# Routing and fetched rows of a mixture-of-experts layer: row parts on VectorE, the inversion a step later, the high part of fetched rows a step earlier

**Profile.** The page is one execution under the profiler, slowest core; times in us unless marked ns, Lnnn a source line. Parts: engine busy times, 40 slices in busy tenths (PEclk is TensorE's granted clock), DMA queues, the critical chain, the costliest instruction groups (busy, mean ns, idle before and its releaser), DMA issues.

```text
span 145.5 us, 2960 instructions
## 1 busy us (share of the span) xinstructions
PE 126.6 (87%) x1053; PEld 97.0 (67%) x1053; DVE 104.5 (72%) x224; ACT 92.2 (63%) x173; POOL 96.3 (66%) x139
## 2 busy tenths in 40 slices
PE   6876779759999989999959989999999999999930
PEld 2345557648777767876757867878787877878710
DVE  1469886969999667739884896686565665758583
ACT  4254525324254388759925978787978879778950
POOL 8648999987788784260186777789947465572360
PEclk9999999999999999999987999999999999999996
DMA  4995002454223231112003223345001000000913
GB/s 114 243 344 177 0 7 89 135 145 125 55 94 105 82 103 46 36 41 72 0 0 90 50 48 52 51 50 27 0 0 50 18 17 25 8 9 15 271 47 99
DMA packets 15789, 10.69 MB, mean 73 GB/s; under 512 B 1456, under 2 KB 14384, under 8 KB 15776
## 3 DMA queue, kind: packets, MB, share of 16 engines
q1 hardware_dynamic: 14464, 8.67, 20.8%
q0 software_dynamic: 1024, 1.49, 6.9%
q10 hardware_dynamic: 288, 0.37, 1.0%
HBM read 7.39 MB, written 3.74 MB: 76 GB/s over the span
## 4 chain that ended last, share of the span: by engine, by line
PE 36%; POOL 21%; DVE 18%; issue 8%; DMA 3%; ACT 3%; POOLq 0%; DVEq 0%; SPq 0%
PE score L1046 6%; PE score L1048 5%; PE score L1047 5%; PE bank L1048 4%; PE bank L1046 4%; POOL w_lo L473 4%; PE bank L1047 4%; DVE shifted L770 3%; DVE h_lo L812 2%; PE bank L1285 2%; POOL shifted L553 2%; POOL xrow L488 2%; POOL w_hi L470 2%; DMA shifted<-mixed_rows 2%; DVE mx L759 2%
## 5 line engine op out<-in xcount | busy, mean ns | idle before, releaser
L812 DVE TENSOR_TENSOR h_lo<-score,h_hi 128x512 fp32r<-128x512 f32 x48 | 32.7, 687 | 19.0 <-ACT h_hi L629 18.7
L622 ACT ACTIVATE score<-score,pb 128x512 f32<-128x512 f32 x48 | 31.8, 662 | 13.7 <-PE score L1048 12.4
L608 ACT ACTIVATE probs<-bank 128x512 f32<-128x512 f32 x24 | 13.5, 596 | 23.6 <-PE bank L1117 23.6
L629 ACT ACTIVATE h_hi<-score 128x512 fp32r<-128x512 f32 x45 | 26.9, 598 | 1.4
L540 POOL DMA_INDIRECT mixed_rows<-xn,row_of x16 | 15.9, 992 | 10.1 <-DVE xn L973 6.4
L473 POOL TENSOR_TENSOR w_lo<-w_raw,w_hi 128x512 fp32r<-128x512 f32 x16 | 20.5, 1283 | 1.3
L1046 PE MATMUL bank<-h_hi,w_lo 128*128 128x512 f32 x48 | 19.5, 407 | 0.0
L1048 PE MATMUL bank<-h_hi,w_hi 128*128 128x512 f32 x48 | 19.1, 399 | 0.0
L1047 PE MATMUL bank<-h_lo,w_hi 128*128 128x512 f32 x48 | 19.0, 396 | 0.0
L1046 PE MATMUL score<-x_hi,w_lo 128*128 128x512 f32 x32 | 14.4, 451 | 0.0
L1117 PE MATMUL bank<-cst,shifted 128*128 128x128 f32 x96 | 13.5, 277 | 0.7 <-ACT probs L608 0.7
(11 more groups left out here) (165 smaller groups left out, 259.7 us busy)
## 6 DMA issues: line engine op xcount, KB each, us to landing
w_raw<-in_w SPq DMA_DIRECT2D x16, 256.0 KB, 2.9
x_rows<-xrow SPq DMA_DIRECT2D x17, 64.0 KB, 1.6
mixed_rows<-y_sb SPq DMA_DIRECT2D x4, 256.0 KB, 5.2
shifted<-mixed_rows SPq DMA_DIRECT2D x4, 256.0 KB, 3.7
X<-in_x SPq DMA_DIRECT2D x2, 256.0 KB, 4.3
mixed_rows<-xn,row_of POOLq DMA_INDIRECT x16, 2.2
out<-X SPq DMA_DIRECT2D x1, 256.0 KB, 2.3
out<-X SPq DMA_DIRECT2D x2, 128.0 KB, 1.8
```

Of the source, the lines that this page charges most:

```text
L622: nc.scalar.activation(score[:, r, :], score[:, r, :], ACT.Gelu, bias=B("b1")[:, at:at + 1]).then_inc(gelu_done, 1)
L629: nc.scalar.activation(h_hi[:, r, :], score[:, r, :], ACT.Copy).then_inc(h_hi_done, 1)
L812: nc.vector.tensor_tensor(h_lo[:, r, :], score[:, r, :], h_hi[:, r, :].bitcast(f32), ALU.subtract).then_inc(h_done, 1)
```

**Starting point.**

- median of 3 runs: 147.89 us (146.83 to 147.91)
- the profiled execution's own time: 147.54 us
- its span in the trace: 145.5 us
- TensorE busy (PE): 126.6 us, 87%
- VectorE busy (DVE): 104.5 us, 72%
- GpSimd busy (POOL): 96.3 us, 66%
- ScalarE busy (ACT): 92.2 us, 63%
- chain that ended last, by engine: PE 36%, POOL 21%, DVE 18%, issue 8%, DMA 3%, ACT 3%

**Task.**

```python
T = b * s; C = 2 * K * T // e                 # 1024 tokens, 512 slots per expert
logits = xt @ Wg;  gates = softmax(logits)
idx1 = argmax(gates);  idx2 = argmax(logits without idx1)
w1 = gate1 / denom;  w2 = gate2 / denom
pos1 = position of the token among the first choices of its expert
pos2 = the same for second choices, behind all first choices
xe = zeros((e, C, d)).at[idx1, pos1].add(xt * keep1[:, None])
xe = xe.at[idx2, pos2].add(xt * keep2[:, None])
h = gelu(einsum('ecd,edf->ecf', xe, W1) + b1, approximate=False)
ye = einsum('ecf,efd->ecd', h, W2) + b2
out = ye[idx1, pos1] * (w1 * keep1) + ye[idx2, pos2] * (w2 * keep2)
```

**Change tried.** The row parts of the token number move from GpSimd to VectorE. The comparison that makes the spots leaves `chunks_of_choices` for a step of its own (`mods_of_choices`, step 9), so that the low part of step 9 runs between them. TensorE inverts after the down product of step 9, not 8. ScalarE makes the high part of fetched rows after the hidden chunk of step n + 2, not n + 3, n being the step after which they are turned. VectorE casts `h_hi` itself at the first chunk of each unit from unit 6 on, where it did so at the last chunk of each unit from unit 8 on, without the last step. On GpSimd the split of `w1` of expert 5 goes ahead of `norm2(7)`.

```diff
-        CHOICE_AT, SECOND_AT, SPOTS_AT, CHUNKS_AT, ROWS_AT, ROOT_AT, GATES_AT, KEPT_AT = 5, 6, 7, 8, 11, 12, 13, 14
-        TANH_AT, SQUARE_AT, PLACE_AT, INVERT_AT = 11, 13, 6, 8
+        CHOICE_AT, SECOND_AT, SPOTS_AT, CHUNKS_AT, MODS_AT, ROWS_AT, ROOT_AT, GATES_AT, KEPT_AT = \
+            5, 6, 7, 8, 9, 11, 12, 13, 14
+        TANH_AT, SQUARE_AT, PLACE_AT, INVERT_AT = 11, 13, 6, 9
...
-        DVE_HIGH, DVE_HIGHS_FROM = HCH - 1, 8
+        DVE_HIGH, DVE_HIGHS_FROM = 0, 6
...
-        XE_HIGH_AT = {n + 3: m for n, m in XE_TURN_AT.items()}
+        XE_HIGH_AT = {n + 2: m for n, m in XE_TURN_AT.items()}
         XE_LOW_AT = {n + 3: m for n, m in XE_TURN_AT.items()}
...
+        def by_dve(n):
+
+            return n % HCH == DVE_HIGH and n >= HCH * DVE_HIGHS_FROM
+
+        def dve_highs(n):
+
+            return sum(map(by_dve, range(n + 1)))
...
             split_w2(4)
             norm2(5)
             norm2(6)
+            split_w1(5)
             norm2(7)
-            split_w1(5)
-
-            pool.wait_ge(chunks_done, 1)
-            flat3 = "p j n e -> p (j n e)"
-            nc.gpsimd.tensor_scalar(row_parts[:, 0].rearrange(flat3), in_chunk[:].rearrange(flat3), token[:, 0:1], 1.0,
-                                    ALU.mult, ALU.mult).then_inc(parts_done, 1)
-
             split_w2(5)
...
-                if c == DVE_HIGH and HCH * DVE_HIGHS_FROM <= n < STEPS - 1:
+                if by_dve(n):
                     return
...
                                         .broadcast_to([P, SLOT_CHUNKS, CHOICES, SPARSE]), ALU.mult)\
                     .then_inc(parts_done, 1)
+                nc.vector.tensor_scalar(row_parts[:, 0].rearrange(flat3), in_chunk[:].rearrange(flat3), token[:, 0:1],
+                                        None, ALU.mult).then_inc(parts_done, 1)
+
+            def mods_of_choices():
+
                 dve.wait_ge(spots_set, 1)
                 nc.vector.tensor_tensor(spot_of, spot[:], r_mod[:].unsqueeze(1).broadcast_to([P, P, CHOICES]),
                                         ALU.is_equal).then_inc(spots_done, 1)
...
-                if n % HCH == DVE_HIGH and HCH * DVE_HIGHS_FROM <= n < STEPS - 1:
+                if by_dve(n):
 
                     dve.wait_ge(gelu_done, n + 1)
                     dve.wait_ge(down_done, n - (RING - 1))
                     nc.vector.tensor_copy(h_hi[:, r, :], score[:, r, :]).then_inc(h_hi_dve_done, 1)
-                    low(r, h_hi_dve_done, m - DVE_HIGHS_FROM + 1)
-                elif n >= HCH * DVE_HIGHS_FROM:
-                    low(r, h_hi_done, n + 1 - (m - DVE_HIGHS_FROM))
+                    low(r, h_hi_dve_done, dve_highs(n))
                 else:
-                    low(r, h_hi_done, n + 1)
+                    low(r, h_hi_done, n + 1 - dve_highs(n))
```

More of the change, by code:

```diff
@@ L407, in _ @@
             link(nc.gpsimd.iota(small_i[:, 0:1], [[0, 1]], base=0, channel_multiplier=1))
-            link(nc.gpsimd.tensor_copy(token[:], small_i[:, 0:1]))
+            nc.gpsimd.tensor_copy(token[:], small_i[:, 0:1]).then_inc(tokens_set, 1)
             pool.wait_ge(consts_set, 1)
@@ L912, in chunks_of_choices @@
                 dve.wait_ge(ends_set, 3)
+                dve.wait_ge(tokens_set, 1)
+                flat3 = "p j n e -> p (j n e)"
                 at = r_pm[:].rearrange("p c (t e) -> p (c t) e", e=EXPERTS)[:, :, SPARSE_EXPERTS[0]:SPARSE_EXPERTS[-1] + 1]
@@ L1013, in _ @@
             routing = {CHOICE_AT: [shift_logits, first_choice], SECOND_AT: [second_choice_a, second_choice_b],
-                       SPOTS_AT: [spots_of_choices], CHUNKS_AT: [chunks_of_choices], ROOT_AT: [root_of_exp],
+                       SPOTS_AT: [spots_of_choices], CHUNKS_AT: [chunks_of_choices], MODS_AT: [mods_of_choices], ROOT_AT: [root_of_exp],
                        ROWS_AT: [rows_of_choices], GATES_AT: [gates_of_choices], KEPT_AT: [gates_within_capacity]}
```

**Outcome.** Slower: a run takes 1.7% more time than it did.

The changed kernel took 149.59 us (median of 4, 149.32 to 150.5) against 147.36 us for the kernel before, run beside it. The ratio is 1.0168 with a 95% interval of 1.0093 to 1.0243: slower by 2.2 us by the medians, 2.5 us by the ratio. The span of the profiled execution grew from 145.5 to 147.8 us.

What follows compares the result with a forecast made beforehand. TensorE's waits in routing and at four sparse units were taken to set the time: 147.9 - 2.4 (routing) + 4.6 (sparse units) = 150.1 us, range 146.0 to 152.0; slower by over 1% given 0.62.

Steps and rivals of the forecast that it cites:

- The size of the loss: At the four sparse units: about 1.15 us more idle TensorE per unit, 4.6 us in all.
- its chain: Per sparse unit, after the turn: high part 0.5, activation 0.7, high copy 0.6, low part 0.6, fetched rows' low part 0.7.
- VectorE's order: At each sparse unit: kept order puts the fetched rows' low part last; product starts near 99.35 instead of 98.21.
- The gain in routing: Routing steps around 72 us: 0.7 + 1.8, about 2.4 us gained if the clock holds, reaching the end.
- 0.7 us less idle time: Routing: TensorE's 1.57 us wait for GpSimd's row parts shrinks to about 0.9 us in two pieces.
- 1.8 us of clock: Just behind the routing wait: granted clock 0.8 and 0.7 in two 3.64 us slices, 1.8 us lost TensorE time, regained.
- Counting nothing for the casts: VectorE's casts from unit 6 on: they relieve ScalarE, which has idle time there anyway, so no gain counted.
- a further loss: New gaps on TensorE could also lower the granted clock and cost more; no size given.

**Why the prediction was right, and where its parts were off.**

**The main cause.** The kernel became slower because ScalarE, which works in order, was told to make the high part of the fetched rows before the activation that was ready first. It idles until the rows are turned (1.66 us at the second sparse unit), and the activation, the high part of h and the copy of y behind it come late. With that one step put back the changed kernel took 145.22 us instead of 149.59. With that step alone moved in the old kernel it took 151.72 us instead of 146.9. By the ratios to the kernel before, the price is 0.0281 x 147 = 4.1 us in the new routing and 0.0313 x 147 = 4.6 us in the old; in the traces the four sparse units lose 4.5 us in both. The routing stretch gives 2.4 us back, and the rest is the loss of 2.2 us that was measured.

**The size of the loss was right, and so was its chain.** The prediction said 1.15 us for each of four sparse units, 4.6 us in all. It added up the durations of the instructions that the new order puts in a row behind the turn of the fetched rows: high part, activation, high copy, low part of h, low part of the fetched rows, and then the first up product. By this sum the product starts 3.84 us after the turn (99.35 against 95.51), where the kernel before took 2.70. In the changed kernel the distance is 3.84 us at all four sparse units, and the units lost 1.16, 1.10, 1.13 and 1.13 us. The durations as the prediction lists them end at 99.2, not 99.35; the 0.1 us from the end of the low part to the start of the product, which the traces show before (98.10 to 98.21) and after (97.81 to 97.91), is most of the difference.

**One wait of two was named.** The prediction put the loss down to VectorE's order, by which the low part of the fetched rows stands behind a late low part of h. At the first sparse unit this is the only wait: the up product followed the low part after 1.42 us of idle time. At the other three TensorE meets another wait before it, which the prediction did not have: 1.05 us ahead of the turn of y, which needs the copy of y that is late on ScalarE for the same reason. The low part still ends last, which is why the sum came out. The up product starts 0.79 us after the turn of y; with the low part moved ahead as well it starts 0.41 us after it. So the low part held TensorE 0.38 us longer than the copy did, and curing it alone cannot give more at these units: the last two gained 0.35 us each, the three waits for the copy remained, and the kernel still took 148.11 us. The root is ScalarE's wait; VectorE's order is only one of its two ways to TensorE.

**The gain in routing: the sum was right in the trace, its terms were not.** The prediction said 0.7 us less idle time and 1.8 us of clock, about 2.4 us. From the up product ahead of the routing (71.12 us before, 71.00 after) to the turn of y that waits for VectorE's combine (86.30 and 83.74) it took 15.18 us before and 12.74 after, 2.44 us less. That this is so close is in part luck, for one term was too large and the other too small. The granted clock was 0.50 from 75.1 to 78.4 us, some 1.7 us of clock, but its first 0.3 us lay over the end of the inversion, whose small products took no longer for it (1.16 us before, 1.17 after). The rows of TensorE behind the inversion, before and then after:

```profile
75.25 0.78 PE L1046 MATMUL score<-x_hi,w_lo 128*128 128x512 f32 x1
75.82 0.63 PE L1047 MATMUL score<-x_lo,w_hi 128*128 128x512 f32 x1
76.25 0.63 PE L1048 MATMUL score<-x_hi,w_hi 128*128 128x512 f32 x1
76.67 0.63 PE L1046 MATMUL bank<-h_hi,w_lo 128*128 128x512 f32 x1
...
78.38 0.43 PE L1047 MATMUL score<-x_lo,w_hi 128*128 128x512 f32 x1
78.64 0.40 PE L1048 MATMUL score<-x_hi,w_hi 128*128 128x512 f32 x1
78.88 0.40 PE L1046 MATMUL bank<-h_hi,w_lo 128*128 128x512 f32 x1
```

```profile
75.60 0.48 PE L1054 MATMUL score<-x_hi,w_lo 128*128 128x512 f32 x1
...
77.31 0.39 PE L1055 MATMUL score<-x_lo,w_hi 128*128 128x512 f32 x1
```

Products start 0.43 us apart at the lower of the two levels (1.2 GHz) and 0.24 us apart at 2.4 GHz. The Trainium skill (TensorE: Matmul & The Clock Gate, "Wait — 56ns, not 53.3ns?") gives 426.7 and 215.7 ns for 512 columns at the two levels; the first agrees with the 0.43 us here, and the rows here at the second are 0.23 to 0.24 us. The seven products behind the inversion take 3.13 us from start to start before (75.25 to 78.38) and 1.71 us after (75.60 to 77.31): the clock cost 1.4 us, not 1.8. That leaves 1.0 us for the waits, where the prediction assumed 0.7. The idle time at the inversion, 1.57 us before, is 0.18 + 0.17 us after, since the up and down products of one more step fill it. These idle times alone would give 1.2 us; what takes 0.2 us of it back was not followed.

Over the whole kernel less arrived: with only the routing stretch changed the kernel took 145.29 us instead of 146.9, 1.6 us by the medians (1.0 to 2.2 by the interval of the ratio). A part of the difference probably lies in the kernel before, whose 13 runs beside the experiments spread from 146.57 to 147.96 us. The profiled one took 147.54 us and lost 1.7 us of clock in the routing stretch. In seven of the 13 runs the mean granted clock is 0.989 to 0.993, which is 1.0 to 1.6 us lost over the whole span, so the clock cannot have fallen there as far as in the profile; these seven took 146.57 to 147.03 us. No trace of such a run was kept, so this is not shown.

**Counting nothing for the casts was right.** With the high part put back the changed kernel took 145.29 us with VectorE's casts as in the kernel before, and 145.22 with the casts from unit 6 on. ScalarE, which they relieve, has idle time: its activations waited 12.4 us in all for TensorE's up products in the kernel before.

**The clock did not fall in the new waits.** The prediction allowed for it as a further loss. The granted clock after the change is 1.00 through all four waits of 1.05 to 1.42 us. Before, it fell at 75.0 us, 0.8 us into 16 small products of 128 x 32 (1.16 us) that followed 1.57 us of idle time at once. After, the same small products followed 0.17 us of idle time and the clock held. That is what the rows show; how much of either makes it fall was not tried.

**What to carry to other kernels.**

On an engine that works in order, moving an instruction ahead pays only if its input is there by then: ask what it will wait for, and which ready instructions will stand behind it. Add up the new row of instructions from their durations and compare it with what the bottleneck does meanwhile; here this gave 1.15 us a unit, and 1.10 to 1.16 were measured. Then look for a second instruction behind the late one that the bottleneck also waits for: it limits what curing the first can give. When several changes come together, undo them one at a time: one number here turned a gain of 1.7 us into a loss of 2.2.

**What the runs showed of the hardware that was not expected.**

The same 128 x 256 product of row parts and token number in bf16 took 1.75 us on GpSimd and 0.28 us on VectorE, 6.3 times less (one row each). The Trainium skill (GPSIMD Engine Reference, "Engine selection") sends elementwise work to VectorE too, but calls GpSimd about twice as slow for two inputs and roughly at line rate for one. Other rows of these traces agree with that: the subtraction of two f32 tiles of 128 x 512 took 1.28 us on GpSimd and 0.69 us on VectorE, and the split of the weights' high part, one f32 tile of 128 x 512 with both factors a constant, 0.62 us on GpSimd beside 0.68 us for VectorE's cast of that size. So the gap of 6.3 belongs to this form, bf16 with a factor per partition that is read from a tile, and not to one input as such; here the measurement decides. GpSimd's form also multiplied a second time by 1.0, which VectorE's did not; but so does the split that took 0.62 us. What makes this form slow was not tried.
